# Moving both dense pieces of a lot behind its edge work, on three engines

## The edit

In `lot` of TensorE, ScalarE and VectorE the first of the two slots is moved behind the engine's last step of edge work, so that both slots stand one behind the other at the end of the lot. GpSimd and the DMA queue of SyncE are not touched, and no instruction is added or taken away.

```diff
@@ TensorE
                 pe.wait_ge(s_mul, n * GROUPS + GROUPS)
                 by_node(*after(it, l, 1), blocks)
+                sums(it, l, banks_of)
                 piece(2 * l)
-                sums(it, l, banks_of)
                 piece(2 * l + 1)
@@ ScalarE
             def lot(it, l, piece):
                 block_out(it, l)
                 weights(*after(it, l, 1))
+                turned_out(*after(it, l, 2))
                 piece(2 * l)
-                turned_out(*after(it, l, 2))
                 piece(2 * l + 1)
@@ VectorE
             def lot(it, l, piece):
                 weigh(*after(it, l, 1))
                 select(*after(it, l, 2))
+                products(*after(it, l, 1))
                 piece(2 * l)
-                products(*after(it, l, 1))
                 piece(2 * l + 1)
```

## The computation

```python
xn = _layernorm(x, axis=-1)
x = x + _L0_gnn_ref(xn, edges, ...) + _L0_mix_ref(xn[None], ...)[0]
x = x + _L0_ffn_ref(_layernorm(x, axis=-1)[None], ...)[0]

# _L0_gnn_ref, for the edges i <- j and 4 heads
Wh = (h @ W.T + b).reshape(N, HEADS, HEAD_DIM)
e = leaky_relu(alpha_src[idx_i] + alpha_dst[idx_j], 0.2)
ex = exp(e - segment_max(e, idx_i)[idx_i])
att = ex / segment_sum(ex, idx_i)[idx_i]
out = segment_sum(att[:, :, None] * Wh[idx_j], idx_i)
```

## The kernel as it stood

| what | before |
|---|---|
| time, median of 3 runs (lowest to highest) | 2958.03 us (2954.34 to 2962.71) |
| profiled execution: its time, its span | 2964.27 us, 2962.4 us |
| TensorE matmul busy | 2122.5 us (72%) |
| VectorE busy | 1874.9 us (63%) |
| ScalarE busy | 857.5 us (29%) |
| GpSimd busy | 2055.8 us (69%) |
| gathers of the lots, first and last start | 504.6 and 2880.1 us |
| GpSimd's waits for the sums, from 544 to 760 us | 4.3 us, the longest 2.8 us |
| the same, from 760 to 2850 us | 0.3 us |

### One profiled run, no edit

One profiled execution on the slowest core, in us unless ns is written; L12 is line 12 of the kernel. 1 busy time (PEld: TensorE's weight loads), 2 busy tenths in 40 slices (PEclk: granted clock), 3 DMA queues, 4 the chain that ended last, 5 costly groups with the idle time before them and its releaser, 6 DMA issues.

```text
span 2962.4 us, 40040 instructions
## 1 busy us (share of the span) xinstructions
PE 2122.5 (72%) x10624; PEld 1440.8 (49%) x10625; DVE 1874.9 (63%) x4274; ACT 857.5 (29%) x1458; POOL 2055.8 (69%) x2150
## 2 busy tenths in 40 slices
PE   0003883577778797886978778887778787787977
PEld 0002552455645555565554555555545555455553
DVE  8997552565755747567575675756656757557473
ACT  8301441132222223322232322323223223322222
POOL 0047776777777777777777777777777777777760
PEclk6556997698989888998989889898889998898887
DMA  6001221544444444444444444444444444444471
GB/s 198 0 4 29 78 71 52 133 107 123 104 107 127 108 129 106 115 120 106 129 105 114 120 108 129 106 115 119 108 108 127 108 130 106 107 128 106 130 87 18
DMA packets 271786, 305.49 MB, mean 103 GB/s; under 512 B 164504, under 2 KB 211118, under 8 KB 271342
## 3 DMA queue, kind: packets, MB, share of 16 engines
q0 software_dynamic: 98016, 251.62, 32.8%
q1 hardware_dynamic: 140104, 18.08, 4.1%
q10 hardware_dynamic: 33480, 33.36, 3.5%
HBM read 276.27 MB, written 26.62 MB: 102 GB/s over the span
## 4 chain that ended last, share of the span: by engine, by line
POOL 31%; PE 25%; issue 13%; DVE 9%; DMA 2%; ACT 2%; ACTq 1%; POOLq 0%; DVEq 0%; SPq 0%; another core or an unknown queue 0%
POOL gathered L993 31%; PE sum_banks L1067 9%; PE f_banks L1086 7%; DVE gathered L1505 2%; DMA gathered<-table,col 1%; PE turned L1037 1%; PE f_banks L1205 1%; DVE onehot L1478 1%; PE f_banks L1109 1%; DVE stats L1618 1%; PE f_banks L1206 1%; PE f_banks L1108 1%; ACTq L847 1%; PE scores L1050 1%; PE f_banks L1111 1%
## 5 line engine op out<-in xcount | busy, mean ns | idle before, releaser
L993 POOL DMA_INDIRECT gathered<-table,col x1872 | 1801.5, 962 | 572.6 <-issue 567.3
L1067 PE MATMUL sum_banks<-gathered,onehot 128*128 128x260 f32 x3744 | 1059.0, 432 | 0.0
L1067 PEld LDWEIGHTS sum_banks<-gathered,onehot 128*128 128x128 f32 x3744 | 756.5, 213 | 149.3 <-issue 13.7
L1505 DVE TENSOR_TENSOR gathered<-gathered,scores 128x512 f32<-128x512 f32 x940 | 582.8, 681 | 8.1
L1487 DVE TENSOR_REDUCE scored<-scores 128x64 f32<-128x192 f32 x235 | 83.7, 356 | 602.9 <-PE scores L1050 485.6
L1246 ACT COPY onehot_t<-turned 128x1024 bf16<-128x1024 bf16 x236 | 238.8, 1012 | 644.7 <-PE turned L1037 635.2
L292 POOL DMA_INDIRECT edge_list<-payload,pos x244 | 236.7, 970 | 248.4 <-DVE pos L436 171.0
L1050 PE MATMUL scores<-t,onehot_t 128*128 x1880 | 121.5, 179 | 272.4 <-DVE gathered L1505 207.0
L1478 DVE TENSOR_TENSOR onehot<-scores,col 128x1024 f32<-128x1024 f32 x236 | 287.7, 1219 | 1.0
L1050 PEld LDWEIGHTS scores<-t,onehot_t 128*128 128x128 bf16 x1880 | 97.2, 99 | 376.4 <-issue 368.6
L1250 ACT ACTIVATE gathered<-e 128x32 f32<-128x32 f32 x235 | 54.0, 230 | 633.6 <-DVE e L1493 633.4
(11 more groups left out here) (327 smaller groups left out, 2507.0 us busy)
## 6 DMA issues: line engine op xcount, KB each, us to landing
gathered<-table,col POOLq DMA_INDIRECT x1880
xn_batch<-xn ACTq DMA_DIRECT2D x13, 512.0 KB, 4.4
x_all<-in_x SPq DMA_DIRECT2D x1, 6144.0 KB
x_batch<-in_x ACTq DMA_DIRECT2D x12, 512.0 KB
out<-xf ACTq DMA_DIRECT2D x12, 512.0 KB
edge_list<-xn_all SPq DMA_DIRECT2D x2, 2176.0 KB, 14.0
edge_list<-payload,pos POOLq DMA_INDIRECT x244
col<-edge_list SPq DMA_DIRECT2D x236, 8.0 KB, 2.4
```

The lines of the kernel that those rows point to most:

```text
L993: g.indirect_dma_start(gathered[:, l, t, :], None, sh["table"], bass.IndirectOffsetOnAxis(ap=col[l][:, t // G, t % G, 0:1], axis=0)).then_ ...
L1067: last = t.matmul(sum_banks[:, ds(banks_of[g], 1), 0:TB].rearrange("p a w -> p (a w)"), onehot[:, l % 3, g * G + k, :], gathered[:, l, g * ...
L1505: v.tensor_tensor(value, value, wgt_psum[:, tiles, :].unsqueeze(3).broadcast_to([P, G, H, HD]), ALU.mult).then_inc(s_mul, 1)
```

## Expected

The prediction took GpSimd's gathers to bound the kernel, 2374 us in all. It added 3 us for the first batch to 2958 us, the other batches' losses staying in the slack, giving 2961 us, range 2951 to 2974 us.

## Timing with the edit

The edit cost 0.86% of the run time.

| what | after |
|---|---|
| time, median of 4 runs (lowest to highest) | 2982.86 us (2979.68 to 2991.56) |
| the kernel before, beside it (4 runs) | 2959.16 us |
| ratio after / before | 1.0086, 95% interval 1.0071 to 1.0100 |
| profiled execution: its time, its span | 2984.35 us, 2982.5 us |
| TensorE, VectorE, ScalarE, GpSimd busy | 2107.6, 1881.3, 864.7, 2052.9 us |

A forecast was written before the change was run, and what follows sets the result against it.

The forecast's parts named there:

- GpSimd's gathers set the pace: On GpSimd: 1872 gathers of 0.96 us with 0.30 us between them, 2374 us in all; eight, about 10.1 us, pace a lot.
- TensorE's waits of about 4 us for the products would mostly go and win little: On TensorE in the lag: these waits mostly go, but VectorE has the same work and stays the limit, so little is won.
- the lost covers cost 3 to 6 us a batch: Where two dependent pieces now stand back to back: lost covers of about 1.4 us, together 3 to 6 us a batch.
- The listed covers: Mix pieces 0 and 1, pieces 8 and 9, and the first mix lot's wait for the output: about 1.4 us lost.
- the lag would stay in the slack, with 3 us lost in the first batch alone: Behind GpSimd: regular batches absorb the 3 to 6 us; only the first, where GpSimd already stalls, passes some 3 us through.
- the 12 us that the six buffers were thought to hold: In the six buffers behind GpSimd: some 12 us of further lag estimated to fit before GpSimd stalls.
- the lag of 21 us: In a batch, before the change: ten lots took 122 us against GpSimd's 101 us; five more lots take the lag back.
- The strongest way to the other side: Hand-overs cost over 2 us in each of twelve heavy lots; about 2 us a batch come through, 2985 us; slower: 0.19.

## Looking back

### Why the prediction was wrong

The measured time was 2982.86 us; forecast were 2961 us, with 2951 to 2974 us as the range and 0.74 for no difference beyond 0.3%.

**The main cause.** With the sums moved ahead of both slots, TensorE reaches them 0.2 to 0.3 us behind the last slot of the lot before, with only the look-up between. ScalarE first has to clear that slot's results and then copy the accumulator out of the bank that the sums need. This is the end of feed-forward slot 5 and the copy behind it (timeline of ScalarE, kernel after), for which the sums, ready at 2233.33 us, started at 2234.69 us:

```profile
2233.17 0.69 ACT L1283 ACTIVATE he<-f_banks,eb 128x512 f32<-128x512 f32 x1 [1.03 <-PE f_banks L1086]
2233.76 0.21 ACT L1311 ACTIVATE gate_e<-gate 128x16 f32<-128x16 f32 x1
2234.17 0.38 ACT L1260 COPY acc<-sum_banks  x1 [0.21 <-issue]
```

So TensorE stood idle for the copy in each batch: 1.4 us and 1.3 us in the feed-forward lots and 2.8 us, where ScalarE also waits for the output, behind the last of them. The lots got longer, GpSimd found no free buffer to gather into in six of the twelve batches, and its idle time grew by 24.9 us, which is the loss. With the copy put ahead of the slots on ScalarE, and all else of the change kept, the ratio to the kernel before fell from 1.0086 to 1.0014. With TensorE's order alone changed it was 1.0059; with VectorE's order alone it was 1.0016.

**That GpSimd's gathers set the pace: right for the kernel before.** A gather took 962 ns before and 961 ns after, and the loss appeared as GpSimd's idle time, 572.6 to 597.5 us. But the pace held only as long as the other engines made up their lag, and after the change they often didn't.

**That TensorE's waits of about 4 us for the products would mostly go and win little: right.** Waits of 3 us or more for them fell from 28 to 1, all of them together from 207.0 to 102.7 us. In the mixer's lots a wait of up to 5.9 us for the copy took their place. That wait costs little of its own: with VectorE's order alone changed it was there as well, and that kernel was only 0.16% slower.

**That the lost covers cost 3 to 6 us a batch: the mechanism was there, the size too small.** A cover is work that an engine does between two steps of which the second waits for another engine. The ten lots from that with feed-forward slots 4 and 5 on took 122.5 us before and 129.5 us after, a mean over the batches behind the first, so it was 7.0 us, not all of which is traced to single waits. The listed covers were mixer slots 0 and 1, feed-forward slots 8 and 9 and the first mixer lot. The first was right: TensorE waits 1.16 us a batch between mixer slots 0 and 1, where it waited for nothing. The second cost nothing: between slots 8 and 9 TensorE has no wait after the change either. The last was right: 2.75 us of waiting for the copy in place of 1.40 us. Left out was the same wait for the copy in the lots behind slots 4 to 7, where before the change a slot lay between the look-up and the sums and there was none. The median lot with feed-forward slots 6 and 7 went from 10.97 to 12.30 us, by the 1.36 us of that wait, and is back at 10.87 us with the copy put ahead.

**That the lag would stay in the slack, with 3 us lost in the first batch alone: this step failed.** The prediction set 3 to 6 us against the 12 us that the six buffers were thought to hold beyond the lag of 21 us, batch by batch, as if each batch began anew. The 12 us were right: before the change the shortest time for which a buffer lay free before the next gather into it was 12.3 to 15.2 us in every batch but the first. But it wasn't asked whether the lots without slots still make up the lag before the next batch begins. They did before: 38 lots of the run waited for a gather, and a batch of 18 lots took 182.7 us from one feed-forward slot 4 to the next (median), as long as its 144 gathers take at GpSimd's pace, 182.6 us. After the change only 12 lots waited for one and such a batch took 186.9 us, so batches began with lag left over from the one before.

The shortest time for which a buffer lay free fell from batch to batch, to 7.0, 1.9 and 0.8 us in the second, third and fourth, and from the fourth on GpSimd stalled. The eighth has 24 lots, and its last lots won the lag back; behind it the time fell again, to 6.9, 4.3 and 1.7 us, and the run ended before it was used up. In all there were 13 gaps of 1.5 to 3.6 us, where there had been one. Two of them lie in the first batch, where they cost 4.0 us more than the one before; that term was about right. Part of the longer lots was still absorbed, as VectorE's waits for gathers fell from 113.2 to 40.5 us; what was not is the 24.9 us of GpSimd.

**The strongest way to the other side** was named as hand-overs that come through with 2 us or more a batch, giving 2985 us, and was taken for the less likely case. Its time came within 3 us, in part by luck: it had the buffers run out in every batch, by more than 2 us in each of twelve lots, and they ran out in six of the twelve batches, by lag carried over.

The order on ScalarE decides since it works through its stream one by one. In the timeline of ScalarE after the change the copy at 2273.47 us stands behind the issue of the output's store at 2271.68 us:

```profile
2271.68 0.41 ACTq L1339 DMA_DIRECT2D out<-xf  x1
2273.47 0.38 ACT L1260 COPY acc<-sum_banks  x1 [8.26 <-issue]
```

The sums that it copies had been complete for 8.4 us by then: their last matmuls on TensorE ended at 2265.10 us. The Trainium skill says in "TensorE: Matmul & The Clock Gate", section "Architectural detail: the array is 16× 32×32, not 1× 128×128", that ScalarE's queue is strictly first in, first out; the trace agrees, with those 8.4 us.

What stays open is the last 0.14 to 0.16%, in the kernel with the copy put ahead and in the one with VectorE's order alone. Both have the products ahead of the slots on VectorE, but that this is the reason was not isolated.

### What to carry to other kernels

When a step is moved earlier on one engine, look at what it waits for on the others, and where that stands in their streams: here the copy had to move along with the sums that it serves. Slack behind a pacing engine has two sizes, the depth of the buffers and what is won back in each period. A period that is longer than the pacing engine's, here 186.9 us against 182.6 us, uses up the buffers in the end, so compare the time of a whole period, not one peak of the lag. And a long row of waits is no price by itself: with the copy put ahead, 260 us of waiting for it went, and 202 us came back as waits for VectorE's one-hots. It matters where a wait lies: the kernels with the waits of 1.4, 1.3 and 2.8 us a batch at the feed-forward lots were 0.6 to 0.9% slower than the kernel before, and one with 138 us of waiting for the copy, but 0, 0 and 1.5 us a batch at these places, was 0.16% slower.

### What the runs showed of the hardware

TensorE ran one product at a higher granted clock after the change, which worked against the loss; how much of the time that is worth was not isolated. Before the change the gate's product in feed-forward slot 4 ran right behind a time with little work on TensorE (2.67 of 6 us), in which the granted clock was 0.50 of full speed, the level of 1.2 GHz (windows 2190 to 2196 and 2196 to 2204 us of the kernel before; the columns are busy time and instructions of each engine, granted clock, DMA share and GB/s):

```profile
2190.00:2196.00 6.00, 2.67 (x17) 2.03 (x17) 3.48 (x11) 1.19 (x3) 4.48 (x6) 0.50 0.39 103
2196.00:2204.00 8.00, 8.00 (x18) 2.49 (x17) 2.48 (x6) 1.96 (x3) 6.17 (x7) 0.74 0.43 113
```

After it, the sums stand ahead of the slot and TensorE has been at work when the product comes; from 2223.6 to 2225.6 us the granted clock is 1.00, the level of 2.4 GHz (timeline of TensorE, kernel after):

```profile
2221.46 1.04 PE L1123 MATMUL f_banks<-ident,xf 128*128 128x128 f32 x8
2223.66 1.88 PE L1086 MATMUL f_banks<-xT,gW 128*4 128x512 f32 x4 [1.16 <-ACT xT L1301]
2225.47 3.70 PE L1086 MATMUL f_banks<-xT,sW 128*128 128x512 f32 x8
```

The four matmuls of the gate take 1.88 us in place of 3.58 us, and over the run one of them with the 128x512 shape takes 630 ns in place of 1038 ns on average. The median lot with slots 4 and 5 is 17.54 us in place of 18.25 us, the only large one that got shorter. So a slower kernel can show the higher mean clock: 0.862 of full speed after, 0.85 before.
